# First attention: a ring of seven PSUM banks, score rows kept in SBUF, transposes and value products in pairs of key tiles

**Trace summary.** The page is one execution under the profiler, slowest core; times in us unless marked ns, Lnnn a source line. Parts: engine busy times, 40 slices in busy tenths (PEclk is TensorE's granted clock), DMA queues, the critical chain, the costliest instruction groups (busy, mean ns, idle before and its releaser), DMA issues.

```text
span 2782.6 us, 45820 instructions
## 1 busy us (share of the span) xinstructions
PE 2626.6 (94%) x15334; PEld 2368.6 (85%) x15334; DVE 2163.1 (78%) x5601; ACT 2020.0 (73%) x4224; POOL 476.6 (17%) x840
## 2 busy tenths in 40 slices
PE   6999999999999999999999999999999999999996
PEld 5889988889888998889988899888988889888995
DVE  6886878878788787887778877888778887788775
ACT  4768777677776787767867678677777777776773
POOL 0000220023101231011300123002230022300233
PEclk9999999999999999999999999999999999999997
DMA  1000000000000000000000000000000000000000
GB/s 37 1 18 1 7 7 1 18 7 7 7 1 18 7 10 4 1 18 7 10 4 1 21 4 12 1 1 21 7 9 1 1 21 7 10 1 1 7 7 12
DMA packets 11319, 23.13 MB, mean 8 GB/s; under 512 B 1360, under 2 KB 7760, under 8 KB 11088
## 3 DMA queue, kind: packets, MB, share of 16 engines
q1 hardware_dynamic: 11088, 20.20, 2.1%
HBM read 10.76 MB, written 9.44 MB: 7 GB/s over the span
## 4 chain that ended last, share of the span: by engine, by line
PE 64%; DVE 20%; ACT 8%; issue 6%; POOL 1%; DMA 0%; ACTq 0%; SPq 0%; DVEq 0%; POOLq 0%
PE ps L1071 19%; PE ps L1073 18%; PE ps L1072 18%; PE ps L1085 9%; DVE mx L865 5%; DVE pt_lo L891 4%; ACT pt_hi L656 3%; ACT p_rows L638 2%; DVE pt_lo L970 2%; ACT p_rows L691 1%; DVE u_tok L947 1%; ACT pt_hi L700 1%; ACT p_rows L725 1%; DVE negmax L885 1%; DVE xt_lo L965 1%
## 5 line engine op out<-in xcount | busy, mean ns | idle before, releaser
L656 ACT ACTIVATE pt_hi<-ps 128x384 fp32r<-128x384 f32 x864 | 425.1, 492 | 344.0 <-PE ps L1085 338.5
L891 DVE TENSOR_TENSOR pt_lo<-ps,pt_hi 128x384 fp32r<-128x384 f32 x864 | 479.0, 555 | 169.8 <-ACT pt_hi L656 161.7
L691 ACT ACTIVATE p_rows<-ps,shift 128x768 f32<-128x768 f32 x432 | 390.4, 904 | 218.1 <-PE ps L1073 207.4
L970 DVE TENSOR_TENSOR pt_lo<-p_rows,pt_hi 128x768 fp32r<-128x768 f32 x432 | 420.9, 974 | 136.8 <-ACT pt_hi L700 135.1
L1085 PE MATMUL ps<-ident,p_rows 128*128 128x128 f32 x2736 | 453.1, 275 | 41.9 <-DVE pt_lo L891 25.8
L1085 PEld LDWEIGHTS ps<-ident,p_rows 128*128 128x128 f32 x2736 | 331.6, 140 | 153.3 <-issue 71.8
L865 DVE TENSOR_REDUCE mx<-ps 128x1 f32<-128x512 f32 x615 | 378.7, 632 | 45.5 <-PE ps L1073 22.2
L638 ACT ACTIVATE p_rows<-ps,negmax 128x512 f32<-128x512 f32 x615 | 397.9, 647 | 20.6 <-DVE negmax L885 14.1
L700 ACT ACTIVATE pt_hi<-p_rows 128x768 fp32r<-128x768 f32 x432 | 365.6, 846 | 41.2 <-PE ps L1073 1.8
L1071 PE MATMUL ps<-pt_hi,v_hi 128*128 128x384 f32 x864 | 358.4, 415 | 2.5 <-ACT y_out L665 2.5
L1071 PE MATMUL ps<-xt_hi 128*128 128x384 f32 x864 | 304.8, 353 | 0.0
(11 more groups left out here) (170 smaller groups left out, 5303.8 us busy)
## 6 DMA issues: line engine op xcount, KB each, us to landing
x_chan<-x SPq DMA_DIRECT2D x24, 384.0 KB, 3.8
y<-y_out SPq DMA_DIRECT2D x48, 192.0 KB, 1.9
t_tok<-eb SPq DMA_DIRECT2D x1, 516.0 KB, 5.6
t_tok<-ew SPq DMA_DIRECT2D x1, 516.0 KB, 6.4
p_rows<-wqkv SPq DMA_DIRECT2D x1, 192.0 KB, 3.4
se_sb<-se SPq DMA_DIRECT2D x1, 68.0 KB, 4.6
biases<-channel SPq DMA_DIRECT2D x1, 2.0 KB, 4.9
```

The costliest lines, as they stand in the source:

```text
L656: act.activation(pt_hi[:, slot, :], ring_bank(step)[:, 0:BW], ACT.Copy)\
L691: act.activation(p1_f[:, w % 2, :].rearrange("p (s w) -> p s w", s=2), ps[:, 2 * (w % 2):2 * (w % 2) + 2, 0:BW], ACT.Exp, bias=shift[:, :])\
L891: dve.tensor_tensor(pt_lo[:, slot, :], ring_bank(step)[:, 0:BW], pt_hi[:, slot, :], ALU.subtract).then_inc(pt_lo_ready, 1)
L970: dve.tensor_tensor(p1_lo[:, w % 3, :], p1_f[:, w % 2, :], p1_hi[:, w % 3, :], ALU.subtract).then_inc(p1_lo_ready, 1)
```

**Old kernel.**

- time, median of 3: 2785.39 us (2783.7 to 2786.59)
- profiled execution, its own time: 2784.48 us
- its span: 2782.6 us
- PE busy: 2626.6 us (94%)
- PEld (weight loads): 2368.6 us (85%)
- DVE busy: 2163.1 us (78%)
- ACT busy: 2020.0 us (73%)
- POOL busy: 476.6 us (17%)
- chain that ended last: PE 64%, DVE 20%, ACT 8%, issue 6%
- mean granted TensorE clock: 0.993
- one 512-column score matmul, start to next start: 0.23 us (140.14 to 140.37)
- three transposes, start to the value matmul behind them: 0.24 us (145.26 to 145.50)
- DVE, maximum of 512 columns of PSUM, mean from 300 us on: 687 ns
- DVE, copy of 512 columns with maximum (`early`), same stretch: 687 ns
- ACT, exponential of 512 columns, same stretch: 691 ns
- PE kept waiting by `pt_lo`, 60 to 235 us: 4.0 us, 9 times

**Reference program.**

```
# layer 0, per batch of 8; x is (8, 128, 48, 48), n = 2304 tokens, C = 128
x  = gn(x);  xf = x.reshape(b, c, n)
q, k, v = Wq xf + bq, Wk xf + bk, Wv xf + bv        # each (128, 2304)
attn = softmax(einsum('bci,bcj->bij', q, k))         # the first attention, rows of 2304
out  = einsum('bcj,bij->bci', v, attn)
x = x_in + gamma * out + x * sigmoid(relu(mean(x) se_w1) se_w2)
# layer 1, on tokens
t = tokens(x);  s = ln(t);  t = t + softmax(s s^T) s         # the second attention
u = ln(t);  t = t + mixture of the 2 best of 8 experts (u)   # router, 128x128 experts
```

**Change tried.** Outside the second attention, banks 0 to 4 join the ring, which then has seven banks; a step waits for the last reader of its own bank (`ring_banks`). While the second attention runs the ring has two banks as before. Scores take a bank of the ring each. DVE copies them to `p_rows` and takes the maximum in the same instruction, and ACT takes the exponential in place in SBUF, in three pieces of 512, 1536 and 256 columns. This is the way that `early` went already; the two are now one kind of step, `score`. Two key tiles are transposed together in every even slot, and value products of two tiles follow, four tiles behind (`values`). The last 256 columns of row 2 of odd blocks have a place of their own in SBUF.

```diff
+EC = [(0, CHUNK), (CHUNK, 3 * CHUNK), (4 * CHUNK, NTOK - 4 * CHUNK)]
...
-LAG0 = 3
+LAG0 = 4
...
+def piece_of(j):
+
+    return next(u for u, (a, w) in enumerate(EC) if a <= j * TILE < a + w)
+
+
+def values(b, n, j):
+
+
+    of = {0: (n - 2, []), 2: (n - 2, [NT - 2, NT - 1]), NT - 1: (n - 1, [NT - 4, NT - 3])}
+    m, tiles = of.get(j, (n - 1, [j - LAG0, j - LAG0 + 1] if j % 2 == 0 else []))
+    if m < 0:
+        return []
+    return [("pv", b, m, t) for t in tiles] + ([("oevac", b, m)] if NT - 1 in tiles else [])
...
     k = j % 6
     row = n * TPB + j // 6
-    last = len(QC) - 1
-    if n < NB and k == last:
-        s += [("scores", b, n, row % TPB, last), ("row_max", b, n, row % TPB)]
-    if n >= 1:
-        s.append(("pt", b, n - 1, j))
-    if n >= 1 and j == 9:
+    if n >= 1 and j % 2 == 0:
+        s += [("pt", b, n - 1, j), ("pt", b, n - 1, j + 1)]
+    if n >= 1 and j == 8:
         s.append(("baset", b, n - 1))
     if n + 1 < NB and j == 13 and (n or not b):
         s.append(("qproj", b, n + 1))
     if n >= 2:
-        s += {4: [("ot", b, n - 2)], 15: [("tnt", b, n - 2)]}.get(j, [])
-    if n >= 1:
-        g = (n - 1) * NT + j - LAG0
-        if g >= 0:
-            s.append(("pv", b, g // NT, g % NT))
-        if g >= 0 and g % NT == NT - 1:
-            s.append(("oevac", b, g // NT))
-    if n < NB and k < last:
-        s.append(("scores", b, n, row % TPB, k))
-    if n < NB and k >= last:
-        s.append(("exp", b, n, row % TPB, k - last))
-    if k < 3 and (TPB + 1 if b else 1) <= row <= NB * TPB:
-        s.append(("exp", b, (row - 1) // TPB, (row - 1) % TPB, k + 2))
+        s += {4: [("ot", b, n - 2)], 14: [("tnt", b, n - 2)]}.get(j, [])
+    products = values(b, n, j)
+    if j < NT - 2:
+        s += products
+    if n < NB and k < len(QC):
+        s.append(("score", b, n, row % TPB, k))
+    if n < NB and k == len(QC) - 1:
+        s.append(("row_max", b, n, row % TPB))
+    if j >= NT - 2:
+        s += products
+    if n < NB and k == len(QC):
+        s.append(("exp", b, n, row % TPB, 0))
+    if 1 <= k + 1 < len(EC) and (TPB + 1 if b else 1) <= row <= NB * TPB:
...
-    beside = {0: [("pv", b, m, NT - 3), ("pv", b, m, NT - 2)],
-              1: [("pv", b, m, NT - 1), ("oevac", b, m), ("rowsum", b, m)],
+    beside = {0: [("pv", b, m, NT - 2), ("pv", b, m, NT - 1)],
+              1: [ ("oevac", b, m), ("rowsum", b, m)],
...
-        merge(beside, {end + 4: [("o1t", b, 4), ("o1add", b, 4)], end + 7: [("o1t", b, 5), ("o1add", b, 5)]})
+        merge(beside, {end + 3: [("o1t", b, 4), ("o1add", b, 4)], end + 5: [("o1t", b, 5), ("o1add", b, 5)]})
...
+def ring_banks():
+
+
+
+    free = [RING0, RING0 + 1, 0, 1, 2, 3, 4]
+    had, bank, before = {}, {}, {}
+    for step in PLAN:
+        kind, b = step[0], step[1]
+        taken = {("s1", 0): (0, 1), ("s1", 1): (2, 3), ("pv1", 0): (4,)}.get((kind, step[-1]), ())
+        if taken:
+            before[step] = [had[i] for i in taken]
+            free = [i for i in free if i not in taken]
+        given = {("s1", LB * NT - 1): ((0, 1), ("s1", b, LB * NT - 2)), ("pv1", LB * NT - 2): ((2, 3), ("s1", b, LB * NT - 1)),
+                 ("o1evac", LB - 1): ((4,), step)}.get((kind, step[-1]))
+        if given:
+            free += given[0]
+            had.update({i: given[1] for i in given[0]})
+        if step in ORDER["ring_full"]:
+            bank[step] = free.pop(0)
+            free.append(bank[step])
+            before[step] = [had[bank[step]]] if bank[step] in had else []
+            had[bank[step]] = step
+    return bank, before
+
+
+RING_BANK, BANK_BEFORE = ring_banks()
...
+        row_space = sb("row_space", [128, 5 * NTOK + EC[-1][1]])
...
+        p_rows = row_space[:, 0:5 * NTOK].rearrange("p (s w) -> p s w", s=5)
...
-        def ring_index(step):
-            return ORDER["ring_full"][step] - 1
-
         def ring_bank(step):
-            return ps[:, RING0 + ring_index(step) % 2, :]
+            return ps[:, RING_BANK[step], :]
+
+        def row_part(n, r, a, w):
+
+            if r == TPB - 1 and n % 2 and a >= EC[-1][0]:
+                return row_space[:, 5 * NTOK + a - EC[-1][0]:5 * NTOK + a - EC[-1][0] + w]
+            return p_rows[:, ROW_BUFFER[r, n % 2], a:a + w]
...
-                    n, r, c = step[2:]
-                    a, w = QC[c]
-                    if c == 0:
-
-                        act.wait_ge(row_max_ready, at(row_max_ready, "row_max", b, n, r))
-                        if n >= 2 and r == 0:
-
-                            act.wait_ge(ring_full, filled(("pt", b, n - 2, NT - 1)))
-                        if n == 1 and r == 0 and b:
-                            act.wait_ge(p1_hi_ready, at(p1_hi_ready, "s1", b - 1, LB * NT - 1))
-                            act.wait_ge(p1_lo_ready, at(p1_lo_ready, "p1low", b - 1, LB * NT - 1))
-                            act.wait_ge(ring_full, filled(("o1t", b - 1, 3)))
-                        if n == 1 and r == 1 and b:
-                            act.wait_ge(tile_added, at(tile_added, "scaled", b - 1, 3, TPB - 1))
-                            act.wait_ge(ring_full, filled(("o1t", b - 1, NB - 1)))
-                        if n == 0 and r == 2:
-
-                            act.wait_ge(xg_lo_ready, at(xg_lo_ready, "xg", b, LB - 1))
-                    if r == 2 and n >= 1:
-
-                        act.wait_ge(ring_full, filled(("pt", b, n - 1, last_tile(c))))
-                    act.activation(p_rows[:, ROW_BUFFER[r, n % 2], a:a + w], ps[:, c, 0:w], ACT.Exp,
-                                   bias=negmax[:, r % 2:r % 2 + 1],
-                                   accum_out=dparts[:, n, r, c:c + 1]).then_inc(p_rows_ready, 1)
-                elif kind == "early_exp":
-                    r, u = step[2:]
-                    act.wait_ge(early_max_ready, at(early_max_ready, "early_max", b, r))
-                    row = p_rows[:, ROW_BUFFER[r, 0], u * LW:(u + 1) * LW]
-                    act.activation(row, row, ACT.Exp, bias=early_negmax[:, r:r + 1],
-                                   accum_out=dparts[:, 0, r, u:u + 1]).then_inc(early_exp_ready, 1)
+                    n, r, u = step[2:]
+                    act.wait_ge(row_max_ready, at(row_max_ready, "row_max", b, n, r))
+                    part = row_part(n, r, *EC[u])
+                    act.activation(part, part, ACT.Exp, bias=negmax[:, r:r + 1],
+                                   accum_out=dparts[:, n, r, u:u + 1]).then_inc(p_rows_ready, 1)
...
-                elif kind == "scores":
+                elif kind == "score":
                     n, r, c = step[2:]
-                    dve.wait_ge(scores_done, at(scores_done, *step))
-                    link(dve.tensor_reduce(mx[:, c:c + 1], ps[:, c, 0:QC[c][1]], AX.X, ALU.max))
-                elif kind == "early":
-                    r, c = step[2:]
                     a, w = QC[c]
                     dve.wait_ge(ring_full, filled(step))
-                    if r == TPB - 1:
+                    if n == 0 and r == TPB - 1 and c == 0:
                         dve.wait_ge(xg_hi_ready, at(xg_hi_ready, "xg", b, LB - 1))
                         dve.wait_ge(xg_lo_ready, at(xg_lo_ready, "xg", b, LB - 1))
-                    if r and not c:
-                        dve.wait_ge(early_max_ready, at(early_max_ready, "early_max", b, r - 1))
-                    dve.tensor_scalar(p_rows[:, ROW_BUFFER[r, 0], a:a + w], ring_bank(step)[:, 0:w], 1.0, None, ALU.mult,
-                                      ALU.max, accum_out=early_mx[:, c:c + 1]).then_inc(early_ready, 1)
-                elif kind == "early_max":
-                    r = step[2]
-                    dve.wait_ge(early_ready, at(early_ready, "early", b, r, len(QC) - 1))
-                    dve.tensor_reduce(early_negmax[:, r:r + 1], early_mx[:, :], AX.X, ALU.max, negate=True)\
-                        .then_inc(early_max_ready, 1)
+                    if n == 1 and r == 0 and c == 0 and b:
+                        dve.wait_ge(p1_hi_ready, at(p1_hi_ready, "s1", b - 1, LB * NT - 1))
+                        dve.wait_ge(p1_lo_ready, at(p1_lo_ready, "p1low", b - 1, LB * NT - 1))
+                    if n == 1 and r == 1 and c == 0 and b:
+                        dve.wait_ge(tile_added, at(tile_added, "scaled", b - 1, 3, TPB - 1))
+                    row = n * TPB + r
+                    if row >= 2 and c == 0:
+                        dve.wait_ge(row_max_ready, at(row_max_ready, "row_max", b, (row - 2) // TPB, (row - 2) % TPB))
+                    dve.tensor_scalar(row_part(n, r, a, w), ring_bank(step)[:, 0:w], 1.0, None, ALU.mult, ALU.max,
+                                      accum_out=mx[:, row % 2, c:c + 1]).then_inc(score_ready, 1)
                 elif kind == "row_max":
                     n, r = step[2:]
-                    dve.wait_ge(vector_chain, chained(step, 0))
-                    dve.tensor_reduce(negmax[:, r % 2:r % 2 + 1], mx[:, :], AX.X, ALU.max, negate=True)\
```

(101 more changed lines are left out.)

**Estimate beforehand.** TensorE was taken to set the pace in full blocks of the first attention, with about 1.5 of 27.8 us waiting. Savings of 58 us in full blocks and 24 in others gave 2785 - 82 = 2703 us, range 2665 to 2752.

**After the run.** The edit saved 2.2% of the run time.

| | before | after |
|---|---|---|
| time, median | 2784.55 us | 2722.62 us |
| ratio, 95% interval | | 0.9776 (0.9756 to 0.9795) |
| span of the profiled execution | 2782.6 us | 2718.8 us |

The kernel is faster by 62 us. The median of the kernel after is of four executions, one of which took 6706.44 us at a granted clock of 0.468 and is not in the ratio; the other three took 2721.4 to 2723.8 us.

The account below looks back on a forecast made before the run.

Parts of the forecast that it names:

- Pairing saves TensorE 0.15 us at each of nine pairs: Full block of the first attention: transposing two key tiles together saves 0.15 us nine times per block, 1.35 us.
- Seven banks give back 0.8 us of waiting per full block: Full block of the first attention: seven banks take about half of TensorE's 1.5 us of waiting, 0.8 us.
- DVE, then 90% busy, gives back 0.4 us: Full block of 25.6 us: DVE's load stays near 22.9 us, so about 0.4 us of the gain is lost.
- 33 full blocks at 1.75 us: Full blocks of the first attention: each saves 1.75 us, 58 us in all.
- 15 others at 1.6 us: Blocks with transposes but few or no scores: each saves 1.6 us, 24 us in all.
- The second attention is unchanged: Second attention: the change neither adds nor saves time there.
- The way to the slower side: DVE bursts delay row maximum and exponential before each block's first transpose; blocks 28.5 us, about 2810 us; slower 0.08.

**Why the kernel came out faster, and which steps of the prediction held.**

**Main cause.** The kernel went from 2784.6 to 2722.6 us because transposes and the small products no longer wait for a PSUM bank. With the banks put back to a ring of two, and the rows of scores still in SBUF and key tiles taken singly, the kernel took 2846.4 us; with seven banks and nothing else changed, 2738.0 us. That is 108 us for the banks. Added up, the rows in SBUF cost 64 us, the banks gave 108 and the pairs of key tiles 15. Before, a transposed tile held one of two banks through ACT's copy (492 ns) and DVE's subtraction (555 ns). From the page of the kernel before:

```profile
L656 ACT ACTIVATE pt_hi<-ps 128x384 fp32r<-128x384 f32 x864 | 425.1, 492 | 344.0 <-PE ps L1085 338.5
L891 DVE TENSOR_TENSOR pt_lo<-ps,pt_hi 128x384 fp32r<-128x384 f32 x864 | 479.0, 555 | 169.8 <-ACT pt_hi L656 161.7
```

From its waits, and from PE's timeline in a block without scores:

```profile
PE ps L1085 <- DVE pt_lo L891: 39.7, 79, 0.7
```

```profile
860.27 0.49 PE L1085 MATMUL ps<-ident,p_rows 128*128 128x128 f32 x3
861.17 0.52 PE L1085 MATMUL ps<-ident,y_out 128*128 128x128 f32 x3 [0.42 <-DVE pt_lo L891]
```

The second triple starts 0.90 us behind the first, where three transposes need 0.33 us. Over the whole kernel PE was idle 39.7 us in front of transposes for `pt_lo` by the profile. Ends of matmuls are modelled, so more can be hidden behind them. A full block, with scores between the transposes as cover, fell by 0.9 us, but a block without scores by 2.9 us (21.7 to 18.8), and the block behind the second attention, whose ring also carries the long output steps (before, transposes waited 10.7 us in 14 times for `t_late`, DVE's sum over the last outputs of the second attention), by 2.8 us (29.5 to 26.7). By the banks alone these last two fell from 22.4 to 18.8 and from 29.5 to 26.7 us. The Trainium skill, Perfetto Trace Analysis, section "Optimizing Tensor Performance", advises that independent matmul groups rotate through different PSUM banks so that one group's evacuation overlaps the next one's matmuls. The runs agree with it: 2846.4 us on two banks, 2738.0 on seven.

**The total.** 2703 us was forecast with a range of 2665 to 2752, and 2722.6 us measured: the direction and range held, the gain was three quarters of the 82 us forecast. The terms behind it held less well, and that the range held was partly luck, as the next paragraphs show.

**Pairing saves TensorE 0.15 us at each of nine pairs: wrong, it saves nothing.** The step read a triple of transposes as 0.24 us and the value matmul behind it as 0.26 in place of 0.18, and took the excess for a cost of changing over. The record only starts the first value matmul early. In the kernel before three transposes and that matmul take 145.76 - 145.26 = 0.50 us; in the changed kernel six and that matmul take 146.03 - 145.20 = 0.83. The difference, 0.33, is three times the 0.11 us between starts of transposes, with nothing left for pairing. The forecast's own sum also priced the triple at 0.26 us in one place and at 0.24 in another. The second evidence used, six transposes in 0.66 us against three in 0.52, came from the chain of waits, which shows a piece only as far as it lies on the chain; in the timeline six take 0.82 us. With single tiles and all else kept the kernel took 2738.0 us, so pairing is worth 15 us and not the 65 us of 48 blocks at 1.35 us. And those 15 us are no work saved: at the edge between two blocks the first transposes waited 0.81 us for the last row's exponential with single tiles and 0.33 us with pairs, where four value products stand between the last score piece and these transposes, not two and a triple. That this order shortens the wait was read from the rows and not varied by itself.

**Seven banks give back 0.8 us of waiting per full block: the block fell by 0.9 us, but out of three terms.** Step by step a full block took 27.8 us before, 28.9 with the rows in SBUF on two banks, 27.35 with seven banks, and 26.9 with pairs as well. So the banks gave 1.55 us, twice the forecast, the rows in SBUF with their order of steps took 1.1, and the order in pairs gave 0.45. By the corrected steps TensorE's own work is 12 wide and 3 narrow score products (9.3 us), 18 value products at 0.53 (9.5), 18 transpose triples at 0.33 (5.9), and about 1.5 of the rest: 26.2 us of the 26.9 that a block now takes.

**DVE, then 90% busy, gives back 0.4 us: not seen.** DVE was busy 89.61 of 108 us (83%) in four full blocks, and PE's only wait there was for the exponential, 1.6 us at five edges. With pairing worth nothing, blocks never became short enough to test it.

**33 full blocks at 1.75 us: 58 us forecast, 25 us measured; 15 others at 1.6 us: 24 forecast, 42 measured.** Full blocks are blocks 2 to 5 of each batch and block 1 of the first: 21.8 + 4.5 - 1.0 us. The others were costed like full ones, but they are where two banks held TensorE longest, as above. The two errors, 33 us too much and 18 us too little, partly cancel, and it is luck that they do. The second attention took back another 12 us. Some 8 us came from the start and the end of the kernel, which the forecast did not name: 4.1 at the end, where the kernel with single tiles took 51.0 us on two banks and 47.0 on seven, and 4.3 at the start, which vary from run to run.

**The second attention is unchanged: wrong, it lost 12 us.** The pieces of 512, 1536 and 256 columns replaced three of 768 also for the next batch's first rows, whose exponentials ACT does during the second attention. With those put back to 768 columns alone, the kernel took 2708.6 us, 14 us less, and the second attention lost nothing. The last batch, which has no next, showed no loss either (153.0 us from the first to the last of its exponentials, before and after). A piece of 1.59 us in place of one of 0.93, on an ACT that is 82% busy (46.60 us of 56.80 in the last third of the third batch's second attention), made DVE wait 3.16 in place of 2.52 us for its next tile, and TensorE 1.08 in place of 0.44 us for the bank that DVE then freed.

**Rows in SBUF are what frees banks 0 to 4, not a gain by themselves.** With them and a ring of two, singly, the kernel took 2846.4 us, 64 us more than before. Of that 12 us are the second attention. A full block lost 1.1 us, and 0.8 us of it is a wait for an exponential at its edge. Which part of the 1.1 us comes from the last score piece standing behind the transposes was not tried.

**The way to the slower side** was blocks of 28.5 us through a late row maximum. Its mechanism is there: the wait for the exponential at the edge is now PE's longest, but 0.33 us per block, not more than the ring gave. With single tiles it was 0.81 us, on two banks, where blocks took 28.9 us, as on seven, where they took 27.35.

**What to carry to other kernels.**

Give short products whose result two engines must read, one behind the other, more than two PSUM banks to go round in, and copy long-lived results out of PSUM to free them; only two and seven banks were measured here, so how many are enough is open. Judge that by the stretches where little other work covers the round trip. Read the cost of a matmul from a whole sequence of starts (three transposes and what follows, against six and what follows), never from one gap, and never from a chain's piece. When an exponential is cut anew, look at every stage that shares the cutting: where ACT feeds DVE and TensorE, a long piece in its queue can hold them up: here 0.66 us more in one piece came back as 0.64 us of waiting on TensorE.

**What the runs showed of the hardware.**

- A transpose of 128x128 float32 has a record of 272 ns in the median and 274 in the mean, but the next starts 0.11 us later: six last 0.82 us (5 x 0.11 + 0.27). The Trainium skill, TensorE: Matmul & The Clock Gate, Part 4, tells of about 275 ns for a transpose of 128x128, there in bf16, in one kernel's context. The records here agree with it, 274 ns; as a price in a queue that is 2.5 times too much.
- The first fp32r matmul behind transposes is recorded 0.42 us long against 0.34, and starts 0.03 us behind the last transpose (median of 208 places); the one after it starts 0.26 us later. Together that is 0.29 us, about as much as a transpose's 0.11 and a value matmul's 0.17 to 0.18 us. It is no switching cost.
- DVE's copy with maximum takes 0.69 us for 512 columns, and a read of the accumulator of 0.08 us stands in its records behind it, as this timeline row of the changed kernel shows; the next copy starts at the same instant (142.93 us), so it delays nothing there.

```profile
142.33 0.68 DVE L881 TENSOR_SCALAR_CACHE_REDUCE row_space<-ps 128x512 f32<-128x512 f32 x1
...
142.93 0.08 DVE L881 DVE_READ_ACCUMULATOR row_space<-ps 128x1 f32 x1
142.93 0.69 DVE L881 TENSOR_SCALAR_CACHE_REDUCE row_space<-ps 128x512 f32<-128x512 f32 x1
```
